# Maximum tiles of a causal attention in units of two banks, each read by VectorE across the bank boundary

**Trace summary.** How to read it: one execution, slowest core, us unless ns; L and a number is a source line. 1 busy time by engine, 2 the same in 40 slices (tenths; PEclk the granted TensorE clock), 3 DMA queues, 4 the chain that set the end, 5 groups by cost and what they waited for, 6 DMA issues and landing times. The chain is left out here.

```text
span 1385.8 us, 38137 instructions
## 1 busy us (share of the span) xinstructions
PE 1253.4 (90%) x9260; PEld 832.4 (60%) x9260; DVE 1174.6 (85%) x4599; ACT 908.5 (66%) x1828; POOL 457.5 (33%) x877
## 2 busy tenths in 40 slices
PE   4999999979999999999999999999999985888785
PEld 3999988855545445455454454454454534778785
DVE  4788888749999999999999999999999963777776
ACT  3666666621778777777777777787777782444442
POOL 3333333210223222222222222222222215777671
PEclk9999999985999999999999999999999997998888
DMA  3466665973445646556466465574664643444431
GB/s 110 155 229 229 227 221 212 252 213 51 76 79 107 93 90 106 84 100 108 78 102 98 83 108 87 97 103 86 99 101 80 107 119 114 157 163 147 159 136 61
DMA packets 121898, 174.11 MB, mean 126 GB/s; under 512 B 44012, under 2 KB 71788, under 8 KB 121804
## 3 DMA queue, kind: packets, MB, share of 16 engines
q1 hardware_dynamic: 121816, 173.30, 53.9%
HBM read 96.08 MB, written 76.02 MB: 124 GB/s over the span
## 5 line engine op out<-in xcount | busy, mean ns | idle before, releaser
L1000 ACT ACTIVATE b_probs<-bank 128x512 f32<-128x512 f32 x1152 | 597.5, 614 | 135.7 <-PE bank L1124 131.9
L1027 DVE CUSTOM_DVE_ANT_0 b_junk<-bank,mask 128x512 bf16<-128x512 f32 (+3 forms) x1032 | 446.8, 488 | 1.4 <-issue 1.2
L1030 DVE TENSOR_REDUCE b_pm<-bank 128x1 f32<-128x512 f32 x516 | 322.5, 684 | 19.5 <-PE bank L1101 18.5
L1143 PE MATMUL bank<-b_probs,b_vx 128*32 128x512 f32 (+3 forms) x3072 | 310.3, 499 | 4.3 <-ACT b_o L985 1.9
L1124 PE MATMUL bank<-qs,ks 50*128 50x512 f32 (+3 forms) x1056 | 293.6, 383 | 4.5 <-ACT b_probs L1000 2.4
L1101 PE MATMUL bank<-ks,qs 48*128 48x512 f32 (+3 forms) x1056 | 277.4, 390 | 10.9 <-PEq L443 6.3
L1101 PEld LDWEIGHTS bank<-ks,qs 48*128 48x128 f32 x1056 | 165.4, 193 | 134.8 <-DVE b_pm L1030 61.6
L145 POOL TENSOR_TENSOR hold_pool<-zero 128x1 f32<-128x1 f32 x192 | 37.1, 193 | 630.8 <-ACT b_probs L1000 478.0
L1124 PEld LDWEIGHTS bank<-qs,ks 50*128 50x128 f32 x1056 | 159.7, 188 | 57.4 <-ACT b_probs L1000 51.3
L960 POOL TENSOR_SCALAR_AFFINE_SELECT b_probs<-b_probs 128x512 f32<-128x512 f32 x256 | 158.0, 635 | 0.0
L1124 PE MATMUL bank<-b_qs,b_ks 50*128 50x512 f32 (+2 forms) x480 | 135.3, 379 | 2.1 <-ACT b_probs L1000 1.2
(11 more groups left out here) (104 smaller groups left out, 2051.5 us busy)
## 6 DMA issues: line engine op xcount, KB each, us to landing
scr_qk<-a_qk SPq DMA_DIRECT2D x64, 512.0 KB, 3.2
qs<-scr_qk SPq DMA_DIRECT2D x132, 128.0 KB, 4.5
ks<-scr_qk SPq DMA_DIRECT2D x132, 128.0 KB, 5.2
scr_o<-b_o SPq DMA_DIRECT2D x64, 256.0 KB, 3.3
b_qs<-scr_qk SPq DMA_DIRECT2D x66, 128.0 KB, 4.0
b_ks<-scr_qk SPq DMA_DIRECT2D x66, 128.0 KB, 4.4
a_x<-x SPq DMA_DIRECT2D x16, 512.0 KB, 3.5
scr_x<-a_x SPq DMA_DIRECT2D x16, 512.0 KB, 2.7
```

The source lines that it names most:

```text
L1000: act.activation(probs[:, PROB_BUF[s], h, :], score_bank(g, t, last)[:], ACT.Exp).then_inc(p_ready, 1)
L1027: ins = dve.tensor_tensor_reduce(junk[:, t % MB, off:off + w], src, mask[:, BANK - w:BANK], 1.0, 0.0, ALU.add, ALU.max, pm[:, g.buf, 0, pl ...
L1030: ins = dve.tensor_reduce(pm[:, g.buf, 1, place(h), i:i + 1], src, AX.X, ALU.max)
L1143: last = pe.matmul(o_bank[2 * D * h:2 * D * (h + 1), col:col + w], vx[g.buf][:, j, h, :], probs[:, PROB_BUF[src], h, off:off + w], start=( ...
```

**Old kernel.**

- time, three runs: median 1385.76 us (1383.72 to 1387.34)
- the profiled execution: 1387.56 us, of which its span is 1385.8 us
- PE busy: 1253.4 us (90%)
- DVE busy: 1174.6 us (85%)
- ACT busy: 908.5 us (66%)
- POOL busy: 457.5 us (33%)
- mean granted TensorE clock: 0.954

**Computes.**

```python
qkv = jnp.einsum('bte,fe->btf', query, in_proj_weight).reshape(b, t, 3, H, D)   # H = 16, D = 16
scores = jnp.einsum('bhqd,bhkd->bhqk', q / math.sqrt(D), k)
scores = jnp.where(causal[None, None], scores, jnp.float32(-jnp.inf))
attn = jax.nn.softmax(scores, axis=-1)
out = jnp.einsum('bhqk,bhkd->bhqd', attn, v)
```

**Modification.** Maximum tiles are gathered in 18 units of two neighbouring banks. A unit holds whole query blocks of one head (blocks 5 and 1, 4 and 2, 6 and 0, or 7 alone), or block 3 of two heads. DVE reads each block with one masked operation, which may run across the bank boundary: 32 operations a group, 128 to 1024 columns wide, none of them plain. The merge of partial maxima is gone, and `part` has two steps. `m_read` counts units: PE waits for it at the first tile of a unit, DVE reads a unit once both its tiles are written, and there are two units of banks. PE's list gets one order, a maximum tile ahead of each score tile, with the maximum tiles one position further ahead. The output bank moves to the fourth place. `turn_m` still follows the event of slot 6, and waits for `part(g, 1)`, which stands behind the first unit of the next group in DVE's list.

```diff
-S_ORDER, M_ORDER = (1, 3, 0, 2), (0, 2, 1, 3)
+S_ORDER = (1, 0, 2, 3)
...
+def unit_of(*tiles):
+
+    pieces, reads, at = [[], []], [], 0
+    for i, h in tiles:
+        reads.append((i, h, at, (i + 1) * P))
+        for k0 in range(0, (i + 1) * P, BANK):
+            w = min(BANK, (i + 1) * P - k0)
+            pieces[at // BANK].append((i, h, k0, w, at % BANK))
+            at += w
...
+UNITS = ([unit_of((5, h), (1, h)) for h in range(GH)] + [unit_of((4, h), (2, h)) for h in range(GH)] +
+         [unit_of((6, h), (0, h)) for h in range(GH)] + [unit_of((3, s), (3, s + 2)) for s in range(2)] +
+         [unit_of((7, h)) for h in range(GH)])
+UNITS = UNITS[:12] + UNITS[14:] + UNITS[12:14]
...
-            def maximum(g, a, n):
...
+            def maximum(g, u):
+
+                pieces, reads = UNITS[u]
+                dve.wait_ge(m_tile, g.at(TILES, 2 * u + 2))
+                if not (g.first and u < 2):
+                    dve.wait_ge(m_read, g.at(NUNIT, u - 1))
+                hold.dve(dve, u % 4)
+                for i, h, off, w in reads:
+                    src = m_pair[u % 2][:, off:off + w]
+                    ins = dve.tensor_tensor_reduce(junk[:, u % 2, off:off + w], src, mask[:, 2 * BANK - w:2 * BANK], 1.0, 0.0,
+                                                   ALU.add, ALU.max, pm[:, g.buf, place(h), i:i + 1])
                 ins.then_inc(m_read, 1)
...
+                for u in range(UNITS_AHEAD):
+                    if u < 2:
+                        part(g, u)
+                    maximum(g.next(1), u)
...
-            def max_tile(g, a, n):
-                t, h = a * GH + n, M_ORDER[n]
+            def max_tile(g, t):
+                u = t // 2
...
-                if not (g.first and t < MB):
-                    pe.wait_ge(m_read, g.at(TILES, t - MB + 1))
-                for i, k0, w, off in MAX_SLOTS[a]:
+                if t % 2 == 0 and not (g.first and u < 2):
+                    pe.wait_ge(m_read, g.at(NUNIT, u - 1))
+                for i, h, k0, w, off in UNITS[u][0][t % 2]:
...
+                        t = (s + AHEAD) * GH + n + 1
...
                 for s in range(NSLOT):
-                    score_tile(g, s, 0, last)
-                    maxima(s, 0)
-                    score_tile(g, s, 1, last)
-                    maxima(s, 1)
-                    maxima(s, 2)
-                    score_tile(g, s, 2, last)
-                    event(g, s)
-                    if s == TURN_SLOT and not last:
-                        turn_m(g.next(1))
-                    maxima(s, 3)
-                    score_tile(g, s, 3, last)
+                    for n in range(GH):
+                        maxima(s, n)
+                        score_tile(g, s, n, last)
+                        if n == GH - 2:
+                            event(g, s)
+                            if s == TURN_SLOT and not last:
+                                turn_m(g.next(1))
```

More of the change, by code:

```diff
@@ L86 @@
 PROB_BUF[LOW_DONE] = 3
-MAX_SLOTS = [
[9 rows of a table removed]
-]
+def unit_of(*tiles):
[6 more added lines that the diff above has]
+            at += w
+    assert at == 2 * BANK and all(sum(p[3] for p in bank) == BANK for bank in pieces)
+    return pieces, reads
+UNITS = ([unit_of((5, h), (1, h)) for h in range(GH)] + [unit_of((4, h), (2, h)) for h in range(GH)] +
+         [unit_of((6, h), (0, h)) for h in range(GH)] + [unit_of((3, s), (3, s + 2)) for s in range(2)] +
+         [unit_of((7, h)) for h in range(GH)])
+UNITS = UNITS[:12] + UNITS[14:] + UNITS[12:14]
+NUNIT = len(UNITS)
+assert NUNIT % 2 == 0 and all(t[1] % 2 == u % 2 for u in range(NUNIT) for t in UNITS[u][1])
 EARLY = (B - 1) * H
 SB, MB = 3, 4
+UNITS_AHEAD = AHEAD * GH // 2
 TURN_SLOT = NSLOT - AHEAD
@@ L1013, in _ @@
             dve.wait_ge(z_ready, 1)
-            def maximum(g, a, n):
-                t, h = a * GH + n, M_ORDER[n]
-                bank = m_bank[t % MB]
-                pieces = [(i, bank[:, off:off + w], w, off, k0 + w == (i + 1) * P) for i, k0, w, off in MAX_SLOTS[a]]
-                dve.wait_ge(m_tile, g.at(TILES, t + 1))
-                if any(diagonal for *_, diagonal in pieces):
-                    if not (g.first and t < MB):
-                        dve.wait_ge(m_read, g.at(TILES, t - MB + 1))
-                    hold.dve(dve, t % 4)
-                for i, src, w, off, diagonal in pieces:
-                    if diagonal:
-                        ins = dve.tensor_tensor_reduce(junk[:, t % MB, off:off + w], src, mask[:, BANK - w:BANK], 1.0, 0.0, ALU.add,
-                                                       ALU.max, pm[:, g.buf, 0, place(h), i:i + 1])
-                    else:
-                        ins = dve.tensor_reduce(pm[:, g.buf, 1, place(h), i:i + 1], src, AX.X, ALU.max)
+            def maximum(g, u):
[8 more added lines that the diff above has]
+                                                   ALU.add, ALU.max, pm[:, g.buf, place(h), i:i + 1])
                 ins.then_inc(m_read, 1)
@@ L1035, in part @@
                 if n == 0:
-                    dve.wait_ge(m_read, g.at(TILES, TILES))
-                    two = slice(KT // 2, KT)
-                    dve.tensor_tensor(pm[:, g.buf, 0, :, two], pm[:, g.buf, 0, :, two], pm[:, g.buf, 1, :, two],
-                                      ALU.max).then_inc(m_chain, 1)
-                    return
-                if n == 1 and not g.first:
-                    dve.wait_ge(m_turned, g.at(1))
-                dve.wait_ge(m_chain, g.at(3, n))
-                whole = pm[:, g.buf, 0, :, :].rearrange("p (s g) i -> p s (g i)", s=2)
+                    dve.wait_ge(m_read, g.at(NUNIT, NUNIT))
+                    if not g.first:
+                        dve.wait_ge(m_turned, g.at(1))
                 if n == 1:
+                    dve.wait_ge(m_chain, g.at(2, 1))
+                whole = pm[:, g.buf, :, :].rearrange("p (s g) i -> p s (g i)", s=2)
+                if n == 0:
                     ins = dve.tensor_scalar(mparts[:, 0:2, 0, :], whole, -1.0, None, ALU.mult)
@@ L1052, in next_maxima @@
             def next_maxima(g):
-                for a in range(AHEAD):
-                    for h in range(GH):
-                        if a == 0 and h < 3:
-                            part(g, h)
-                        maximum(g.next(1), a, h)
+                for u in range(UNITS_AHEAD):
+                    if u < 2:
+                        part(g, u)
+                    maximum(g.next(1), u)
             def step(g, last):
@@ L1068, in step @@
                     return
-                for a in range(AHEAD, NSLOT):
-                    for h in range(GH):
-                        maximum(g.next(1), a, h)
+                for u in range(UNITS_AHEAD, NUNIT):
+                    maximum(g.next(1), u)
                 next_maxima(g.next(1))
-            for a in range(NSLOT):
-                for h in range(GH):
-                    maximum(Group(0, 0), a, h)
+            for u in range(NUNIT):
+                maximum(Group(0, 0), u)
             next_maxima(Group(0, 0))
@@ L1112, in score_tile @@
                     if t == SB:
-                        pe.wait_ge(m_read, NG * TILES + AHEAD * GH)
+                        pe.wait_ge(m_read, NG * NUNIT + UNITS_AHEAD)
                     if t >= SB + MB:
@@ L1460, in macaron @@
         ar = Arena(nc, ctx)
-        psum = [ctx.enter_context(nc.psum_tensor(f"bank{n}", [P, BANK], F32)) for n in range(8)]
+        pairs_of_banks = [ctx.enter_context(nc.psum_tensor(f"banks{n}", [P, 2 * BANK], F32)) for n in range(4)]
+        psum = [pairs_of_banks[n // 2][:, n % 2 * BANK:(n % 2 + 1) * BANK] for n in range(8)]
         ident = ar.sb("ident", [P, P])
```

37 lines of the change are left out of this document (16 added, 21 removed), and 9 rows, old and new, of the table MAX_SLOTS.

**Effect.** The kernel now needs 1.3% less time.

The changed kernel takes 1367.08 us (median of four runs, 1362.71 to 1372.15), the kernel before 1386.05 (four runs). The ratio is 0.9866, with a 95% interval of 0.983 to 0.9903. The prediction was 1367 in a range of 1358 to 1388.

A forecast was written before the change was run, and what follows sets the result against it. The loop of PE and ACT bounds the kernel. Period 25.28 - 0.75 + 0.08, called 24.60; 31 x 0.68 = 21.1 us saved, plus 2 lost at the start: profiled 1387.56 becomes 1368.5, median 1367; range 1358 to 1388.

The forecast's parts named there:

- The bound: In ordinary slots the loop of PE and ACT takes 2.65 us; DVE causes only 0.75 us a group.
- rival E: Maxima on DVE were the bound: the period falls some 1.7 us, the time to 1335; chance 0.08.
- The transpose: PE's wait for `mparts` before the transpose goes, with 0.12 us to spare: gain 0.75 us a group.
- The handover: PE's third maximum tile of a burst waits for DVE to read the unit two before: 0.08 us a group lost.
- The slope by which rival C was priced: Each further 0.1 us in the start of DVE's reading costs 0.05 a slot, 0.4 us a group.
- rival C: A unit's reading starts at 1.25, not 0.98: the handover decides, period 26.0, time 1410, slower; chance 0.13.
- The estimate of two slots: Two slots with the third maximum tile waiting for DVE take 5.33 us for 5.30, 0.015 us a slot.
- The crossing of banks: A DVE operation over 512 columns pays nothing at the bank boundary; at worst 1.6 us a group.
- The start: At the start of stage B, at clock 0.50, units cost about 2 us; bounds 0 and 4.

The follow-up runs named there:

- e2: The kernel before, with its 16 plain reductions a group reading 256 columns, not 512 (the other halves left out of the maxima): 1376.68 us.
- e4: The changed kernel, with each block over 512 columns read without its first 256 (left out of the maxima): 1355.38 us.
- e1: The kernel before, with the merge and both steps on `mparts` moved ahead of the next group's first tile in DVE's list: 1365.39 us.
- e5: The changed kernel, with the last step on `mparts` behind two units of the next group in DVE's list, not one: 1407.59 us.
- e12: The kernel before, single banks and 48 operations, with PE's maximum tiles one position further ahead: 1372.64 us.
- e10: The kernel before without the merge of partial maxima, so blocks 4 to 7 have maxima of part of the keys: 1374.20 us.
- e6: The changed kernel, with a memset of 128 columns of SBUF ahead of each unit's reading by DVE: 1383.01 us.
- e3: The changed kernel, with each block over 512 columns read by two operations, one a bank, and partial maxima merged as before: 1385.66 us.
- e9: The changed kernel, with PE's maximum tiles one position less ahead and the score heads in the order 1, 3, 0, 2: 1798.43 us.

**Why the prediction was right.**

**The bound.** Right. DVE busy for 95% of the stretch wasn't the pace, and with that rival E is out: e2 takes 4.3 us a group from it in the kernel before and e4 about as much in the changed one, and the first moves the period by nothing, the second by 0.17. One reading was not complete. For slot 5 I gave ACT's copy as the reason that the last score tile comes 1.51 us into the burst. The maximum tile ahead of it waits for DVE:

```profile
732.23 0.38 PE L1101 MATMUL bank<-ks,qs 48*128 48x256 f32 x1 [0.20 <-DVE b_pm L1027]
```

This is the row of 5.5 us above. Without it that slot would be little shorter: 3.32 us in the changed kernel and 3.31 in e4, for 3.35. So DVE was the last release at two places of the period and not at one, and the second was worth 0.03 to 0.04 us.

**The transpose.** The term was 0.75 us, the slot lost 0.80. That the wait in front of the transpose is the gain is shown from both sides: e1 removes it in the kernel before, with all of DVE's work left in place, and lands on the changed kernel's time; e5 brings it back in the changed kernel, and is slower than before. The sum took the reading of the first unit to begin 0.98 us into the burst, it was 0.94, and `mparts` to be complete at 2.40; it was 2.36.

**What I named as its cause was not all of it.** I wrote that `mparts` stood behind two tiles before and behind one unit after. Both are 1024 columns and two operations: 1.32 us from the first reading to the last step before, with the first step on `mparts` between the tiles, and 1.23 after, with that step ahead of them. That is 0.09 of a difference. The rest is when the first of them is read: 1.81 us into the burst before, at a burst from 734.16, and 0.94 after.

```profile
735.97 0.69 DVE L1027 CUSTOM_DVE_ANT_0 b_junk<-bank,mask 128x512 bf16<-128x512 f32 x1
```

The number 0.98 had that in it, the words didn't. e12 shows the larger part: with the tiles one position further ahead the last tile of a group is written ahead of the event, and the wait falls to 0.1. e10 shows the merge, 0.39. The two overlap, since 0.39 and 0.7 are more than the 0.80 there is. A lighter DVE is a likely third condition: with its list as it was, e12 returns 0.14 in slot 5 and e1 0.18 behind the transpose. That is argued only. e2 doesn't test it, since the last twelve tiles of a group in DVE's list hold masked pieces only, which it leaves as they were.

**The handover.** 0.08 us a group was expected and about 0.14 is seen in two slots, with 0.03 back elsewhere; e4 takes it away (24.42). The estimate of two slots, 5.33 us, is the first pair to the hundredth (2.64 + 2.69), the next is 5.39. The slope by which rival C was priced, 0.4 us a group for 0.1 us of lateness, is too steep: e6 and e3 give 0.3, because three pairs of slots grow by the lateness, and I had counted on four. Rival C itself was one edit away: e9 is a handover that decides. But its mechanism is another than the late start of a reading, and its price 8 us a group at full clock, and 14 with the clock that falls, where I had said 1.3.

**The crossing of banks.** I took nothing, and it costs nothing: 1.16 us from one 1024-column reading to the next, for 1.15 by slope and restart.

```profile
717.88 1.22 DVE L1033 CUSTOM_DVE_ANT_0 b_junk<-banks,mask 128x1024 bf16<-128x1024 f32 x1
...
719.04 1.22 DVE L1033 CUSTOM_DVE_ANT_0 b_junk<-banks,mask 128x1024 bf16<-128x1024 f32 x1
```

**The start.** 2 us was expected, 0.5 to the first transpose and 1.8 in the first period are seen. I had put it all ahead of the first transpose; the second part lies where the score tiles begin at the low clock.

The period came out at 24.59 for 24.60, and the median at 1367.08 for 1367. That the median agrees to 0.1 us is luck, since stage A's end moves by 2 us between these two executions and by 3.5 between all the profiles, and what follows the last transpose by 11.

**What to carry to other kernels.**

An engine at 95% can be one that holds up the others at only one or two places of a period. Take the smallest period of the trace, write down which release ends each stretch of it, and price an edit only where its engine is that release; then check it by taking work away, as e2 and e4 do. When single buffers are joined to pairs, look at what lies between the two writes of a pair: here an event of 1 us between them turned a gain of 1% into a loss of 30%. And before a wide operation is built to relieve a wait, see whether the step that is waited for can simply stand earlier in its list: four lines of e1 were worth as much as the change. Compare periods before medians: parts of a run that an edit doesn't touch can move by more than the edit is worth.

**What the hardware did that I had not expected.**

**The clock at the start of stage B.** All kernels enter it at a granted 0.50, of which full speed is 1.00 (1.2 and 2.4 GHz), after PE has been idle for 6.3 us. It rises again at 350 us in the kernel before and in the changed one. Between e1 and e2, which differ in DVE's list alone, that moment differs by 17 us, in one profiled execution of each. Two stretches of 5 us in the kernel before, e1, and e2:

```profile
340.00:345.00 5.00, 5.00 (x29) 3.00 (x26) 5.00 (x10) 4.13 (x8) 2.15 (x5) 0.50 1.02 145
355.00:360.00 5.00, 4.58 (x34) 1.96 (x26) 4.73 (x29) 3.09 (x7) 0.00 (x0) 1.00 0.01 2
```

```profile
340.00:345.00 5.00, 5.00 (x28) 2.70 (x27) 3.92 (x8) 2.79 (x6) 1.37 (x3) 0.50 1.08 136
355.00:360.00 5.00, 5.00 (x34) 2.19 (x28) 2.74 (x16) 2.33 (x5) 0.00 (x0) 0.79 0.01 2
```

```profile
340.00:345.00 5.00, 4.80 (x49) 3.00 (x48) 4.83 (x36) 4.26 (x10) 1.59 (x4) 1.00 0.67 74
355.00:360.00 5.00, 4.97 (x40) 2.61 (x40) 2.84 (x8) 3.84 (x9) 2.13 (x5) 1.00 0.49 102
```

e2 is at full clock from 340 us, e1 only from 357, and its first period is 29.3 us for 25.7. PE was busy all the while: 41 of the 43 us that the kernel before spends at 0.50 from stage B's first matmul on, 51 of 52 in e1. That long first period takes back the 1.9 us that e1 is ahead of the changed kernel at the first transpose: to the second one they need 54.0 and 54.1 us. What decides the moment none of these runs settles.

**The clock behind the last transpose.** In the last stage the granted clock goes back and forth between 0.50 and 1.00 in every kernel. Before it begins to, it stays at 1.00 for 75 us in e1 and for 17 in e6, and what follows the last transpose takes 263.8 and 274.8 us, with the same code:

```profile
1150.00:1220.00 70.00, 60.50 (x469) 56.01 (x468) 54.47 (x184) 33.36 (x75) 57.63 (x71) 1.00 0.47 159
```

```profile
1160.00:1230.00 70.00, 56.76 (x406) 54.22 (x405) 48.05 (x155) 30.39 (x68) 49.06 (x62) 0.90 0.42 141
```

The kernel before (51 us at 1.00, then 268.9 in all) and e3 (27 and 271.4) lie between them. What sets the length of that stretch is open too. The 11 us between e1 and e6 are more than half of what the change is worth.

**A clock that keeps falling.** In e9 the granted clock of stage B goes back and forth between 0.50 and 1.00; its mean over stretches of 100 us from 400 to 1500 us is 0.64 to 0.87. A handover that costs 8.2 us a group at full clock became 14.4. Single falls of a few us are in e5 (two) and e12 (one, at 729 us), and none between 360 and 1100 us in the kernel before and in the changed one.

**A memset that costs half its row.** It is 0.165 us by its row, but with it the readings of 1024 columns follow each other 1.24 us apart where they follow 1.16 apart without it (e6, and the changed kernel). The next operation begins while the memset still shows as busy, and its own row is shorter, 1161 ns for 1222.
